# Softmax of an attention kernel: exponential before the transposition instead of after it

**Trace summary.** One profiled execution on the slowest core, in us unless ns is written; L12 is line 12 of the kernel. 1 busy time (PEld: TensorE's weight loads), 2 busy tenths in 40 slices (PEclk: granted clock), 3 DMA queues, 4 the chain that ended last, 5 costly groups with the idle time before them and its releaser, 6 DMA issues.

```text
span 1035.8 us, 33871 instructions
## 1 busy us (share of the span) xinstructions
PE 962.7 (93%) x12112; PEld 839.9 (81%) x12112; DVE 923.4 (89%) x3460; ACT 933.6 (90%) x1889; POOL 934.5 (90%) x967
## 2 busy tenths in 40 slices
PE   0889999999999999999999999999999999999996
PEld 0778888888888888888887888888888888888884
DVE  4789989999898999989899898999989899998774
ACT  2799999999999999999998999999999999999982
POOL 3599998999999898999999999899999989899872
PEclk9999999999999999999999999999999999999999
DMA  9536373563927537374662927446383653825312
GB/s 281 128 55 126 70 183 114 101 187 53 215 73 159 139 70 217 53 180 99 152 152 41 211 73 177 121 100 188 52 215 73 159 139 53 230 50 111 114 43 82
DMA packets 219638, 130.45 MB, mean 126 GB/s; under 512 B 206289, under 2 KB 206545, under 8 KB 211153
## 3 DMA queue, kind: packets, MB, share of 16 engines
q1 hardware_dynamic: 219472, 128.29, 51.7%
HBM read 44.37 MB, written 33.55 MB: 75 GB/s over the span
## 4 chain that ended last, share of the span: by engine, by line
PE 76%; DVE 11%; POOL 4%; ACT 4%; issue 3%; DMA 1%; SPq 0%; DVEq 0%; ACTq 0%
PE t_bank L373 18%; PE m_bank L436 11%; PE m_bank L425 9%; PE s_bank L364 9%; PE s_bank L365 9%; PE o_bank L391 5%; PE m_bank L418 5%; PE o_bank L393 5%; PE o_bank L392 5%; ACT scores L682 2%; POOL probs_low L746 2%; DVE v_high L610 2%; DVE scores L494 2%; DVE mask_scaled L601 1%; DVE routed L555 1%
## 5 line engine op out<-in xcount | busy, mean ns | idle before, releaser
L746 POOL TENSOR_TENSOR probs_low<-probs 128x512 f16<-128x512 f32 x512 | 535.4, 1062 | 26.2 <-ACT probs L675 25.3
L682 ACT ACTIVATE scores<-scores,neg_max 128x256 f32<-128x256 f32 x1024 | 464.3, 508 | 0.0
L494 DVE CUSTOM_DVE_ANT_0 scores<-s_bank,mask_scaled 128x256 f32<-128x256 f32 x1024 | 399.3, 413 | 61.1 <-PE s_bank L365 55.9
L675 ACT ACTIVATE probs<-t_bank,exp_scale 128x512 f32<-128x512 f32 x512 | 351.7, 687 | 45.4 <-PE t_bank L373 44.3
L373 PE MATMUL t_bank<-ident,scores 128*128 128x128 f32 x2048 | 311.2, 275 | 4.5 <-ACT scores L682 2.1
L373 PEld LDWEIGHTS t_bank<-ident,scores 128*128 128x128 f32 x2048 | 239.4, 141 | 72.2 <-issue 47.2
L364 PE MATMUL s_bank<-kT,qT 128*128 128x256 f16 x1024 | 252.0, 273 | 21.2 <-DMA kT<-k_twice 18.6
L365 PE MATMUL s_bank<-kT,qT 128*128 128x256 f16 x1024 | 251.9, 273 | 0.0
L391 PE MATMUL o_bank<-v_high,probs 128*128 128x65 f16 x2048 | 237.6, 194 | 6.0 <-DVE x L510 3.3
L392 PE MATMUL o_bank<-v_low,probs 128*128 128x64 f16 x2048 | 238.3, 193 | 0.0
L393 PE MATMUL o_bank<-v_high,probs_low 128*128 128x65 f16 x2048 | 237.9, 193 | 0.0
(11 more groups left out here) (56 smaller groups left out, 1173.0 us busy)
## 6 DMA issues: line engine op xcount, KB each, us to landing
x_in<-in_x SPq DMA_DIRECT2D x32, 1024.0 KB, 6.1
out<-x SPq DMA_DIRECT2D x32, 1024.0 KB, 4.9
ctx_in<-in_ctx SPq DMA_DIRECT2D x16, 512.0 KB, 8.9
qT<-q_split SPq DMA_TRANSPOSE x128, 3.2
b_sb<-in_wb SPq DMA_DIRECT2D x1, 1024.0 KB, 8.5
kT<-k_twice SPq DMA_TRANSPOSE x64, 3.3
mask_in<-in_mask SPq DMA_DIRECT2D x1, 256.0 KB, 6.1
w_sb<-in_wr SPq DMA_DIRECT2D x1, 64.0 KB, 12.7
```

Of the source, the lines that this page charges most:

```text
L494: dve.tensor_tensor_reduce(scores_sb[n % 4][:, r, :], s_bank[n % 2][:, r * SEQ:(r + 1) * SEQ], mask_scaled[t // TPB % 2][:, t % TPB, :], - ...
L675: act.activation(probs[n % RING][:].rearrange("p c r s -> p (c r s)"), t_bank[n % 2][:], ACT.Exp, scale=exp_scale[:, t // TPB % 2:t // TPB ...
L682: last = act.activation(s, s, ACT.Identity, bias=neg_max[:, n % 4, r:r + 1], scale=-1.0)
L746: pool.tensor_tensor(probs_low[n % RING][:].rearrange("p c r s -> p (c r s)"), p, p.bitcast(BF16)[:, 1::2], ALU.subtract).then_inc(rest_re ...
```

**Starting point.**

| what | us |
|---|---|
| time, median of 3 runs (lowest to highest) | 1040.85 (1038.11 to 1041.52) |
| the profiled execution: its own time | 1037.61 |
| the profiled execution: span of the core | 1035.8 |
| PE busy | 962.7 (93%) |
| PEld busy | 839.9 (81%) |
| DVE busy | 923.4 (89%) |
| ACT busy | 933.6 (90%) |
| POOL busy | 934.5 (90%) |
| DVE busy, in tenths of each of 40 equal slices of the span | 4789989999999898999989899998989899998774 |

**Computes.**

```python
def _L0_xattn_ref(q, k, v, start_pos, mask):
    ...
    scores = jnp.einsum('bsgrd,btgd->bgrst', xq, xk) / math.sqrt(HEAD_DIM)
    scores = scores + mask
    probs = jax.nn.softmax(scores.astype(jnp.float32), axis=-1).astype(q.dtype)
    out = jnp.einsum('bgrst,btgd->bsgrd', probs, xv)
    return out.reshape(b, s, N_HEADS * HEAD_DIM)
def _L0_ffn_ref(x, A, B, Wr, br):
    ...
    router_logits = jnp.einsum('bsd,hd->bsh', x, Wr) + br
    scores = H * jax.nn.softmax(router_logits, axis=-1)
    low = jnp.einsum('bsd,hrd->bshr', x, A)
    out = jnp.einsum('bshr,hor,bsh->bso', low, B, scores)
    return SCALING * out
x = x + _L0_xattn_ref(_layernorm(x, axis=-1), ctx_1024, ctx_1024, 0, mask_SxS2_ff0)
x = x + _L0_ffn_ref(_layernorm(x, axis=-1), L0_ffn_A, L0_ffn_B, L0_ffn_Wr, L0_ffn_br)
```

**Change tried.** The exponential moves ahead of the turn. DVE's mask operation now takes the negated scale as an operand of one value per partition in place of the constant -1.0, so that its result is in units of the exponent. ACT then takes the exponential in row form, with the maximum as bias and the constant -1.0 as scale, where it only shifted before. PE turns probabilities, and ACT copies them from PSUM to SBUF, where it took the exponential before. The small operation that makes the scale waits for an earlier use of the scale by DVE instead of ACT. The lists of slots of all five engines are ordered anew; those of POOL and SP are left out below.

```diff
@@ -32,7 +32,7 @@
-LAG_SHIFT, LAG_T, LAG_EXP, LAG_REST, LAG_PV = 1, 3, 3, 4, 6
+LAG_EXP, LAG_T, LAG_MOVE, LAG_REST, LAG_PV = 1, 3, 3, 4, 6
@@ -40,93 +40,93 @@
 
 PE_SLOTS = [
     ["SCORES", "TURN", "VALUES"],
-    ["SCORES", "TURN", "VALUES"],
-    [(-2, "LT", 0), (-1, "XT", 0), "SCORES", "TURN", "VALUES"],
-    ["SCORES", (-1, "XT", 1), "TURN", "VALUES"],
+    ["SCORES", "TURN", (-1, "XT", 0), "VALUES"],
+    ["SCORES", "TURN", (-2, "LT", 0), "VALUES"],
+    [(-1, "XT", 1), "SCORES", "TURN", "VALUES"],
     ["SCORES", (-2, "FIN", 0), "TURN", "VALUES"],
     ["SCORES", (-2, "FIN", 1), "TURN", "VALUES"],
-    ["SCORES", "TURN", "VALUES"],
     ["SCORES", "TURN", "VALUES", (2, "KALL", 0)],
-    ["SCORES", (-2, "FIN", 2), (-2, "FIN", 3), "TURN", "VALUES", (-1, "XT", 2)],
+    ["SCORES", (-2, "FIN", 2), "TURN", "VALUES"],
+    ["SCORES", (-2, "FIN", 3), "TURN", "VALUES"],
+    ["SCORES", "TURN", "VALUES", (-1, "XT", 2)],
     ["SCORES", (-1, "XT", 3), "TURN", "VALUES"],
     ["SCORES", "TURN", "VALUES", (-1, "LOW", 0)],
-    ["SCORES", "TURN", "VALUES"],
     ["SCORES", "TURN", "VALUES"],
     ["SCORES", "TURN", "VALUES"],
     ["SCORES", (-1, "LOW", 1), "TURN", "VALUES"],
     ["SCORES", "TURN", "VALUES"],
 ]
 DVE_SLOTS = [
-    [(-1, "NORM", 4), (-2, "R", 4), "MASK0", "MASK1", (-2, "R", 5), (-1, "REC", 5)],
-    ["MASK0", (2, "BN1", 0), "MASK1"],
-    ["MASK0", "MASK1", (-1, "BN2", 1)],
-    ["MASK0", "MASK1", (-1, "NORM", 5), (2, "BN1", 1), (-1, "REC", 6)],
-    ["MASK0", "MASK1", (-2, "FIN", 0), (-1, "NORM", 6)],
+    [(-1, "REC", 4), "MASK0", (2, "BN1", 0), (-2, "R", 4), "MASK1"],
+    [(-2, "R", 5), "MASK0", "MASK1", (1, "KV", 1), (-1, "NORM", 4)],
+    [(-1, "BN2", 1), (2, "KMAX", 0), (1, "DUP", 0), "MASK0", (-1, "REC", 5), "MASK1"],
+    [(-1, "REC", 6), (2, "BN1", 1), "MASK0", (-1, "NORM", 5), "MASK1"],
+    ["MASK0", "MASK1", (-2, "FIN", 0)],
+    [(-1, "NORM", 6), (-2, "FIN", 1), "MASK0", "MASK1", (-1, "REC", 7)],
     ["MASK0", "MASK1"],
-    [(2, "KMAX", 0), (1, "DUP", 0), (-2, "FIN", 1), "MASK0", "MASK1", (-1, "REC", 7)],
-    [(2, "BN1", 2), (2, "KOP", 0), "MASK0", "MASK1", (-1, "NORM", 7)],
-    [(2, "KOP", 1), (0, "REC", 0), (2, "BN1", 3), (-2, "FIN", 2), "MASK0", (2, "AG1", 0), (-2, "FIN", 3), "MASK1"],
-    [(2, "KOP", 2), (2, "KOP", 3), (0, "NORM", 0), "MASK0", "MASK1", (2, "KOP", 4), (0, "REC", 1)],
-    [(2, "KOP", 5), (2, "KOP", 6), (1, "DUP", 1), "MASK0", (2, "KOP", 7), "MASK1"],
-    [(-1, "BN2", 2), (2, "KOP", 8), (2, "KV", 0), "MASK0", (0, "NORM", 1), "MASK1"],
-    [(0, "REC", 2), "MASK0", "MASK1"],
-    ["MASK0", (-1, "BN2", 3), "MASK1", (-1, "AG2", 0), (0, "NORM", 2), (0, "REC", 3)],
-    ["MASK0", (0, "BN2", 0), (-1, "R", 0), "MASK1", (-1, "R", 1)],
-    [(0, "NORM", 3), "MASK0", (-1, "R", 2), "MASK1", (2, "KV", 1), (0, "REC", 4), (-1, "R", 3)],
+    [(-1, "NORM", 7), (2, "KOP", 0), "MASK0", (-2, "FIN", 2), "MASK1", (2, "BN1", 2), (2, "KOP", 1)],
+    [(2, "BN1", 3), (2, "KOP", 2), "MASK0", (-2, "FIN", 3), (2, "AG1", 0), "MASK1", (2, "KOP", 3), (0, "REC", 0)],
+    ["MASK0", "MASK1", (0, "NORM", 0)],
+    [(2, "KOP", 4), (2, "KOP", 5), (0, "REC", 1), "MASK0", "MASK1", (0, "NORM", 1), (2, "KOP", 6), (1, "DUP", 1), (2, "KOP", 7)],
+    [(-1, "BN2", 2), (2, "KOP", 8), "MASK0", "MASK1"],
+    [(0, "REC", 2), (2, "KV", 0), (-1, "BN2", 3), "MASK0", "MASK1"],
+    ["MASK0", "MASK1", (-1, "AG2", 0), (0, "NORM", 2)],
+    [(0, "REC", 3), "MASK0", (0, "BN2", 0), (-1, "R", 0), (0, "NORM", 3), (-1, "R", 1), "MASK1", (-1, "R", 2)],
+    ["MASK0", "MASK1", (-1, "R", 3)],
 ]
 ACT_SLOTS = [
-    ["EXP", "SHIFT", (-2, "LT", 0)],
-    ["EXP", (-1, "XT", 0), "SHIFT"],
-    ["EXP", "SHIFT"],
-    ["EXP", "SHIFT", (-1, "XT", 1)],
-    ["EXP", "SHIFT"],
-    ["EXP", "SHIFT", (1, "XN1", 1)],
-    ["EXP", "SHIFT"],
-    ["EXP", "SHIFT"],
-    ["EXP", (-1, "XT", 2), "SHIFT"],
-    [(-1, "XT", 3), "EXP", (1, "QH", 1), "SHIFT"],
-    ["EXP", "SHIFT"],
-    ["EXP", "SHIFT"],
-    ["EXP", "SHIFT"],
-    ["EXP", "SHIFT"],
-    [(2, "XN1", 0), "EXP", "SHIFT"],
-    ["EXP", (-1, "REXP", 0), "SHIFT", (2, "QH", 0)],
+    ["MOVE", "EXP"],
+    [(1, "QH", 0), "MOVE", (-1, "XT", 0), "EXP"],
+    ["MOVE", "EXP", (-2, "LT", 0), (-1, "XT", 1)],
+    [(1, "XN1", 1), "MOVE", "EXP"],
+    ["MOVE", "EXP"],
+    ["MOVE", "EXP"],
+    ["MOVE", "EXP", (1, "QH", 1)],
+    ["MOVE", "EXP"],
+    ["MOVE", "EXP", (-1, "XT", 2)],
+    ["MOVE", "EXP", (-1, "XT", 3)],
+    ["MOVE", "EXP"],
+    ["MOVE", "EXP"],
+    ["MOVE", "EXP"],
+    ["MOVE", "EXP", (2, "XN1", 0)],
+    ["MOVE", "EXP", (-1, "REXP", 0)],
+    ["MOVE", "EXP"],
 ]
...
@@ -229,7 +229,7 @@
         ctx_pow = sb("ctx_pow", [P, 5])
-        exp_scale = sb("exp_scale", [P, 2])
+        neg_scale = sb("neg_scale", [P, 2])
         v_unscale = sb("v_unscale", [P, 2])
@@ -247,7 +247,7 @@
         masked = sem("masked")
-        shifted = sem("shifted")
+        exp_done = sem("exp_done")
         turned = sem("turned")
@@ -366,7 +366,7 @@
             def turn(n):
-                wait_for(pe, shifted, n + 1)
+                wait_for(pe, exp_done, n + 1)
                 wait_for(pe, probs_ready, n - 1)
@@ -493,7 +493,7 @@
                     scores_sb[n % 4][:, r, :], s_bank[n % 2][:, r * SEQ:(r + 1) * SEQ],
-                    mask_scaled[t // TPB % 2][:, t % TPB, :], -1.0, BIG, ALU.add, ALU.min,
+                    mask_scaled[t // TPB % 2][:, t % TPB, :], neg_scale[:, t // TPB % 2:t // TPB % 2 + 1], BIG, ALU.add, ALU.min,
                     neg_max[:, n % 4, r:r + 1]).then_inc(masked, 1)
@@ -588,8 +588,8 @@
                 elif m == 5:
-                    wait_for(dve, probs_ready, (b - 1) * TPB * SLOTS)
-                    op = dve.tensor_scalar(exp_scale[:, b % 2:b % 2 + 1], power, 2.0 ** -23, None, ALU.mult)
+                    wait_for(dve, masked, (b - 1) * TPB * NH)
+                    op = dve.tensor_scalar(neg_scale[:, b % 2:b % 2 + 1], power, -2.0 ** -23, None, ALU.mult)
                 elif m == 6:
@@ -669,18 +669,17 @@
         def _(act):
-            def exponentiate(t, n):
+            def exponentiate(n):
+                for r in range(2):
+                    wait_for(act, masked, 2 * n + r + 1)
+                    p = scores_sb[n % 4][:, r, :]
+                    last = act.activation(p, p, ACT.Exp, bias=neg_max[:, n % 4, r:r + 1], scale=-1.0)
+                last.then_inc(exp_done, 1)
+
+            def probs_move(n):
                 wait_for(act, turned, n + 1)
                 wait_for(act, pv_done, n - RING + 1)
-                act.activation(probs[n % RING][:].rearrange("p c r s -> p (c r s)"), t_bank[n % 2][:], ACT.Exp,
-                               scale=exp_scale[:, t // TPB % 2:t // TPB % 2 + 1]).then_inc(probs_ready, 1)
-
-            def shift(n):
-                for r in range(2):
-                    wait_for(act, masked, 2 * n + r + 1)
-                    s = scores_sb[n % 4][:, r, :]
-                    last = act.activation(s, s, ACT.Identity, bias=neg_max[:, n % 4, r:r + 1], scale=-1.0)
-                last.then_inc(shifted, 1)
+                act.copy(probs[n % RING][:].rearrange("p c r s -> p (c r s)"), t_bank[n % 2][:]).then_inc(probs_ready, 1)
@@ -725,14 +724,14 @@
                 te, _, ne = pair(t, k, LAG_EXP)
-                ts, _, ns = pair(t, k, LAG_SHIFT)
+                tm, _, nm = pair(t, k, LAG_MOVE)
                 for entry in ACT_SLOTS[k]:
                         if present(te):
-                            exponentiate(te, ne)
-                    elif entry == "SHIFT":
-                        if present(ts):
-                            shift(ns)
+                            exponentiate(ne)
+                    elif entry == "MOVE":
+                        if present(tm):
+                            probs_move(nm)
                     elif side_tile(t, entry) is not None:
```

More of the change, by code:

```diff
@@ L94 @@
+    ["MOVE", "EXP"],
[4 more added lines that the diff above has]
+    ["MOVE", "EXP"],
 ]
 POOL_SLOTS = [
+    [(-1, "RES", 1), "REST"],
+    [(1, "QL", 0), (1, "VL", 0), "REST"],
     ["REST"],
     ["REST"],
[L98 to L105, removed]
@@ L106 @@
-    ["REST", (1, "QL", 2)],
-    ["REST", (1, "QL", 3), (0, "RES", 0)],
-    ["REST", (-1, "LN2", 0)],
     ["REST"],
     ["REST"],
-    ["REST", (0, "RES", 1)],
+    [(1, "QL", 1), "REST"],
+    ["REST", (-1, "RES", 2), (1, "VL", 1)],
+    ["REST", (-1, "RES", 3)],
+    [(1, "QL", 2), "REST"],
+    [(2, "LN1", 0), "REST"],
+    ["REST", (0, "RES", 0)],
+    [(1, "QL", 3), "REST", (-1, "LN2", 0)],
+    ["REST"],
+    ["REST"],
+    ["REST"],
 ]
 SP_SLOTS = [
-    [(1, "KT", 2)],
+    [(3, "X", 0), (1, "KT", 3)],
@@ L115 @@
     [],
     [],
-    [(1, "KT", 3)],
-    [(1, "QT", 1)],
-    [(-3, "OUT", 0)],
-    [],
-    [],
-    [(3, "X", 0), (3, "CTX", 0)],
-    [(1, "QT", 2)],
+    [(-2, "OUT", 0)],
+    [],
+    [(3, "CTX", 0), (1, "QT", 1)],
+    [(1, "QT", 2)],
+    [],
     [(1, "QT", 3)],
     [],
-    [(2, "QT", 0), (2, "KT", 0)],
+    [(2, "QT", 0)],
     [],
```

(2 more changed lines are left out.)

**Estimate beforehand.** No engine was taken as clearly the limit, as they feed each other through rings. From 1041 us, 25 us of PE's waits go and 10 us return for the fuller DVE: 1026 us, a gain of 1.4%, between 1006 and 1050 us.

**Outcome.** Slower: a run takes 5.1% more time than it did.

The changed kernel takes 1092.77 us (median of 6 runs, 1085.24 to 1094.16) against 1039.01 us before: a ratio of 1.0506, 95% interval 1.0472 to 1.054. It is slower by 53.8 us.

A forecast was written before the change was run, and what follows sets the result against it.

The forecast's parts named there:

- I expect about 25 us of these 46 to go and some 10 us to come back: PE's waits: 24.7 us before the routed tile's turn, 21.6 us of weight loads; 10 us return as waits for DVE.
- ACT's term: ACT's second pass becomes a plain PSUM copy, 687 to 585 ns, 52 us less; pass over scores stays 508 ns.
- DVE's term: Mask operation's per-partition scale costs 56 ns x 1024 = 57 us in full; about half counted, 30 us, DVE about 96% busy.
- The strongest way to the other side: DVE pays the whole 57 us, is 980 us busy and sets the end at about 1050 us; slower had 0.28.

**Why the prediction was wrong.**

Forecast were 1026 us and a gain of 1.4%; measured were 1092.8 us and a loss of 5.1%.

**The main cause: the new order in which SP starts transfers makes the transposes of q late, once in two tiles, and everything behind stands still.** The new lists with the old arithmetic took 1093.3 us, as much as the whole change; the new arithmetic with the old lists took 1052.0 us. Putting the store and the loads of x and of the context ahead of one transpose of q in the untouched kernel took 1093.7 us. So such an order of transfers is enough for a loss of this size; which of the three transfers does it was not separated. In the changed kernel the loss sits where this predicts: every second tile went from 30.6 to 34.8 us, the others from 31.0 to 31.3 us, and the transposes of q landed 5.1 us after their start where it was 3.2 us before (medians of all 128). ACT waits 43.2 us for them (4.5 us before), and PE 39.6 us for the move of x that stands behind this wait in ACT's list.

**What a wait of PE costs beyond itself.** After one such wait, of 3.28 us, the granted clock was 0.50 from 418 to 420 us, and four turns took 1.06 us instead of 0.60 us. Over the span the mean granted clock is 0.977 (1.000 before), so about 2 x (1 - 0.977) x 1092 = 50 us ran at 1.2 GHz. All of it lies in eleven of the 13 slowed tiles: PE was busy 31.2 to 32.7 us in each of these, and 29.8 us in the two whose clock stayed at 1.00, with waits of 3.10 and 2.12 us. So not every such wait was followed by a fall. Against 29.8 us the eleven have about 22 us more busy time between them (an estimate from these busy times). Of the 56.5 us by which the span grew, 40.8 us are idle time of PE and 15.7 us, on balance over all tiles, more busy time. The Trainium skill, page "TensorE: Matmul & The Clock Gate", section "HAM oscillation — how this bites in real kernels", describes a kernel in which each wait for a transfer lets the clock fall, and the work behind it starts slow each time. This trace agrees in eleven of the 13 tiles and not in the other two.

**The step that failed: "I expect about 25 us of these 46 to go and some 10 us to come back."** The first half held: the wait before the turn of the routed tile went from 24.7 to 2.3 us and that of the weight loads for scores from 21.6 to 3.4 us, 40.6 us in all (the second was hardly idle time of PE itself, which stood 2.1 us for these scores before). The second half took the fuller DVE for the only source of new waits, and put them at 10 us. About 66 us came: PE's idle time before the turn of x went from 0.9 to 41.0 us, behind the late transfers, and that before the multiplication with the values from 6.0 to 31.9 us, for POOL and DVE. The latter doesn't hang on the late q: with SP's list of before and x loaded ahead of the store it was still 38.0 us (19.3 us for POOL and 18.7 us for DVE). So the new lists put other waits in the place of those that went, and even the undisturbed tiles took 31.3 us, not less than the 31.0 us of before.

The five lists were read as relief alone; no sentence asks which transfers now stand behind which on SP. The prediction didn't look at SP's list at all, though the change moves the store and the loads of x and of the context ahead of the second transpose of q. SP's timeline of the kernel before would have shown the third transpose of the keys standing until DVE's second copy of them, and the gap of 9 us between the transpose of q (385.58 us) and the copy that needs it done (394.69 us).

**ACT's term was right.** ACT was to lose 52 us in the pass out of PSUM and keep its pass over the scores. The copy out of PSUM takes 586 ns (585 foreseen), the pass in row form 514 ns (508 foreseen). ACT is busy 43 us less, and idle instead.

**DVE's term was mis-sized.** The mask operation's new operand was counted with half of its 56 ns hidden, 30 us. It costs 469 - 413 = 56 ns, as the pair of small operations had it, and nothing of it is hidden: the group grew by 55.2 us. The kernel's time, though, grows by less: with this operand alone the kernel before took 1055.5 us, 17.7 us more. In the changed kernel it costs nothing that can be measured, since the waits for transfers rule: 1092.8 us with the new arithmetic, 1093.3 us with the old, on the same lists.

**The strongest way to the other side was the wrong one.** It put the slowdown down to a full DVE at about 1050 us. That is about what the new arithmetic took on the old lists (1052.0 us, DVE 92% busy), not what happened: in the changed kernel DVE is busy for 86% of the span.

**What stays open.** With SP's list of before alone in the changed kernel q was no longer late, but x was, and the time fell only to 1083.5 us. Taking the late transfers out as far as was tried gave back 28 us of the 54 us: 1069.9 us with SP's list of before and x loaded ahead of the store, 1064.9 us with two entries of DVE's list put back as well. So in the changed kernel itself half of the loss is not removed by any of these runs. The remaining 25 us (kernel before in the same runs: 1040.1 us) are partly transfers that still come late (9 us of waits for the context, whose load has 8% of the chain that ended last) and partly, it seems, DVE: after those two entries moved it is busy 34 us longer, and PE waits for it before the multiplication with the values 33.4 us instead of 18.7 us. The new arithmetic by itself cost 14 us on the old lists (1052.0 us), so a part of that size may have nothing to do with transfers. Whether lists exist on which the new arithmetic is faster than 1039 us was not tried; no run with it came below 1052.0 us. The first of the tiles that are later disturbed took 30.1 us in the changed kernel, against 30.6 us before and with the old arithmetic on the new lists; that is a hint, and no more.

**What to carry to other kernels.**

When a change moves the order of work, read first the list of the engine that starts the transfers: for each entry ask what it waits for, what stands behind it, and who has to have the landed data when. Here 2.5 MB of loads and stores started just ahead of a small transfer that somebody waits for cost 55 us by themselves, more than the 14 us of the arithmetic that the change was about. And a wait of 2.0 to 3.7 us on a PE that is otherwise full can count for more than its length: in eleven of 13 tiles the work behind it ran at 1.2 GHz.

**What was not expected of the hardware.**

The same operations of DVE took very different times by where they stood in the lists. The scaling of the values to 16 bit (L610, 128x1024) took 1591 ns on average before and 749 ns in the changed kernel; the second copy of the keys took 413 ns before, 658 ns in the changed kernel and 1137 ns when it was moved to the start of its slot. In the kernel before such an operation at 415.23 us lasted 1.64 us while POOL worked without a gap. These runs do not isolate the cause; the sums matter all the same, as the new lists with the old arithmetic left DVE 25 us less busy (898.5 us against 923.4 us).

Starting a transpose of q also held SP itself for longer: a single start took up to 7.3 us in the changed kernel, against 5.1 us at most before, and 2.1 us instead of 1.3 us in the median. With only the store and the loads put ahead of q in the kernel before, the longest was 6.4 us and the median stayed at 1.3 us. So the higher median does not come from that order alone; its cause was not sought.
